# Attention scores as two row tiles of 64, a unit's loads over every fourth partition, and values one unit later

### What does this kernel compute?

```python
q, k, v = norm(x) @ Wq + bq, ctx @ Wk + bk, ctx @ Wv + bv      # (4, 512, 256) seen as (2, 1024, 256)
# 16 heads of 16 channels: heads 0-7 attend within segments of 256 tokens,
# heads 8-15 within segments of 512, over every second token of them (again 256)
scores = einsum('bnqhd,bnkhd->bnhqk', qi, ki) * 16 ** -0.5
o = einsum('bnhqk,bnkhd->bnqhd', softmax(scores), vi)
x = x + (sigmoid(norm(x) @ Wg + bg) * o) @ Wo + bo
x = x + base_swiglu(norm(x)) + top-2 of 8 experts(norm(x))     # 256 -> 704 -> 256
```

### What was edited?

The two heads of a pair become two row tiles: each matmul of the scores takes 64 rows and 256 columns, and the two heads alternate and write to different banks. The zeros in `k_st` and their memsets go. The columns of Wq, Wk and their biases are put in another order before the launch, so that one load brings 4 KB per partition to every fourth partition: 8 loads for a unit where there were 12. Values and row sums of unit u are made in the middle of unit u+1, from eight buffers of probabilities where there were six. ScalarE copies them out of PSUM (`take_values`), and VectorE divides in SBUF, between `maxima_columns` and `maxima_rows`.

```diff
-QBUF, PBUF = 3, 6
+QBUF, PBUF = 3, 8
 def load_unit(u, halves):
-    tab = qk_tab[u].rearrange("j (g r) t -> j r g t", g=PAIRS)
+    tab = qk_tab[u].rearrange("(v j) (r g) t -> j v r (g t)", v=2, g=PAIRS)
     for c in range(2 * halves[0], 2 * halves[1]):
-        rows = slice(2 * HDIM * c, 2 * HDIM * (c + 1))
-        sp.dma_start(q_st[b][rows, :, :].bitcast(F32), tab[2 * (c // 2)]).then_inc(ld_unit[b], 16)
-        for k in range(2):
-            rows = slice(HDIM * (2 * c + k), HDIM * (2 * c + k + 1))
-            sp.dma_start(k_st[b][rows, :, k * SEG:(k + 1) * SEG].bitcast(F32),
-                         tab[1 + 2 * (c % 2)][k * HDIM:(k + 1) * HDIM]).then_inc(ld_unit[b], 16)
+        for dst, src in ((q_st[b], tab[0, c // 2]), (k_st[b], tab[1, c % 2])):
+            sp.dma_start(dst[c:P:4, :, :].rearrange("p g t -> p (g t)").bitcast(F32), src)\
+                .then_inc(ld_unit[b], 16)
...
+def take_values(u):                                   # ScalarE
+    sc.wait_ge(pv_ps, u + 1)
+    if u >= 2:
+        sc.wait_ge(o_ev, u - 1)
+    sc.activation(vsum[u % 2][:, :, :], view(bank[4], 2, SEG), ACT.Copy).then_inc(vsum_rdy, 1)
...
     exps(u, 2)
     exps(u, 3)
+    if u:
+        take_values(u - 1)
     split_high(FRONT_CHUNKS + 2 * u, 0, (FRONT_CHUNKS + 2 * u) // 2)
...
 def scores(u, hp):                                    # TensorE
     for qb in range(2):
-        n = 8 * u + 2 * hp + qb
-        if n >= 2:
-            pe.wait_ge(m_rdy, n - 1)
-        pe.matmul(bank[6 + qb][:, :], q_st[u % QBUF][:, hp, qb * P:(qb + 1) * P],
-                  k_st[u % QBUF][:, hp, :], start=True, stop=True).then_inc(s_ps, 1)
+        for k in range(2):
+            n, rows = 8 * u + 2 * hp + k, slice(64 * k, 64 * (k + 1))
+            if qb == 0 and n >= 2:
+                pe.wait_ge(m_rdy, n - 1)
+            last = pe.matmul(bank[6 + k][:, qb * SEG:(qb + 1) * SEG], q_st[u % QBUF][rows, hp, qb * P:(qb + 1) * P],
+                             k_st[u % QBUF][rows, hp, :], start=True, stop=True)
+            if qb == 1:
+                last.then_inc(s_ps, 1)
 def scores_t(u, hp):
     for kb in range(2):
-        n = 8 * u + 2 * hp + kb
-        if n >= 4:
-            pe.wait_ge(p_rdy, n - 3)
-        for k in range(2):
-            o = bank[n % 4][:, k * SEG:(k + 1) * SEG]
-            keys = slice(k * SEG + kb * P, k * SEG + (kb + 1) * P)
-            pe.matmul(o, k_st[u % QBUF][:, hp, keys], q_st[u % QBUF][:, hp, :], start=True, stop=False)
-            last = pe.matmul(o, pick[:, 2 * hp + k, :], mrow[u % 2][:, :], start=False, stop=True)
-        last.then_inc(st_ps, 1)
+        for maxima in range(2):
+            for k in range(2):
+                n, rows = 8 * u + 2 * hp + k, slice(64 * k, 64 * (k + 1))
+                o = bank[n % 4][:, kb * SEG:(kb + 1) * SEG]
+                if kb == 0 and not maxima and n >= 4:
+                    pe.wait_ge(p_rdy, n - 3)
+                if maxima:
+                    last = pe.matmul(o, pick[rows, hp, :], mrow[u % 2][rows, :], start=False, stop=True)
+                else:
+                    last = pe.matmul(o, k_st[u % QBUF][rows, hp, kb * P:(kb + 1) * P],
+                                     q_st[u % QBUF][rows, hp, :], start=True, stop=False)
+                if maxima and kb == 1:
+                    last.then_inc(st_ps, 1)
...
     scores_t(u, 1)
     if more:
         scores(u + 1, 1)
-    scores_t(u, 2)
+    if u:
+        values(u - 1)
     if more:
         scores(u + 1, 2)
+    scores_t(u, 2)
     scores_t(u, 3)
     if more:
         scores(u + 1, 3)
-    values(u)
-    row_sums(u)
+    if u:
+        row_sums(u - 1)
     if more:
         turn_maxima(u + 1)
+values(UNITS - 1)
+row_sums(UNITS - 1)
...
-def inverse_sums(u):                                  # VectorE
-    ve.wait_ge(pv_ps, u + 1)
-    mark(ve.reciprocal(rinv[:, :], bank[4][:, SEG:2 * SEG]))
 def normalise_values(u):
-    chained()
-    ve.tensor_tensor(attn[:, SEG * u:SEG * (u + 1)], bank[4][:, 0:SEG], rinv[:, :], ALU.mult).then_inc(o_ev, 1)
+    ve.wait_ge(vsum_rdy, u + 1)
+    if u:
+        ve.wait_ge(o_ev, u)
+    step(ve.reciprocal(rinv[:, :], vsum[u % 2][:, 1, :]))
+    ve.tensor_tensor(attn[:, SEG * u:SEG * (u + 1)], vsum[u % 2][:, 0, :], rinv[:, :], ALU.mult).then_inc(o_ev, 1)
...
         maxima_columns(u + 1)
+    if u >= 2:
+        normalise_values(u - 2)
+    if u + 1 < UNITS:
         maxima_rows(u + 1)
-    inverse_sums(u)
+for u in range(UNITS - 2, UNITS):
     normalise_values(u)
```

More of the change, by code:

```diff
@@ L168, in build @@
         q_st = [sb(f"q_st{b}", [P, PAIRS, SEG], F32R) for b in range(QBUF)]
-        k_st = [sb(f"k_st{b}", [P, PAIRS, 2 * SEG], F32R) for b in range(QBUF)]
-        nmax = [sb(f"nmax{h}", [P, 2, GH]) for h in range(2)]
+        k_st = [sb(f"k_st{b}", [P, PAIRS, SEG], F32R) for b in range(QBUF)]
+        nmax = [sb(f"nmax{h}", [P, 2, 2, PAIRS]) for h in range(2)]
         block1 = sb("block1", [P, 2, 2 * HDIM])
-        pT = [sb(f"pT{r}", [P, 2, 2, SEG]) for r in range(3)]
+        vsum = [sb(f"vsum{h}", [P, 2, SEG]) for h in range(2)]
+        pT = [sb(f"pT{r}", [P, 2, 2, SEG]) for r in range(PBUF - 3)]
         over = Zone(route.at, route.end)
         ctx2 = Zone(over.at, over.end).sb("ctx2", [P, NSEG - 2, 2 * D])
-        pT += [over.sb(f"pT{r}", [P, 2, 2, SEG]) for r in range(3, PBUF)]
+        pT += [over.sb(f"pT{r}", [P, 2, 2, SEG]) for r in range(PBUF - 3, PBUF)]
         over = Zone(front0, front0 + 4 * KD * D * 4)
-        pick = over.sb("pick", [P, GH, P], F32R)
+        pick = over.sb("pick", [P, PAIRS, P], F32R)
         mrow = [over.sb(f"mrow{h}", [P, SEG], F32R) for h in range(2)]
@@ L243, in build @@
         consts = sem("consts")
-        pads_rdy = sem("pads_rdy")
         dv = sem("dv")
@@ L267, in build @@
         pv_ps = sem("pv_ps")
+        vsum_rdy = sem("vsum_rdy")
         o_ev = sem("o_ev")
@@ L465, in _ @@
                 if i == 2:
-                    sp.wait_ge(pads_rdy, 1)
                     sp.wait_ge(qk_stored[0], at(qk_stored[0], 32))
@@ L584, in _ @@
                 rsqrt1(h, h)
-            for b in range(QBUF):
-                step(pool.memset(k_st[b][:, :, :].bitcast(F32), 0.0))
-            pool.sem_inc(pads_rdy, 1)
             step(pool.memset(block1[:, :, :], 0.0))
@@ L603, in _ @@
             step(pool.memset(mcol[:, :, :].bitcast(F32), 0.0))
-            pool.tensor_tensor(pick[:, :, :], ident[:, 0:GH].unsqueeze(2).to_broadcast([P, GH, P]),
-                               ident[:, GH:2 * GH].unsqueeze(2).to_broadcast([P, GH, P]), ALU.add).then_inc(picks_rdy, 1)
+            one_of = [ident[:, r:r + PAIRS].unsqueeze(2).to_broadcast([P, PAIRS, P]) for r in (0, PAIRS, 64, 64 + PAIRS)]
+            step(pool.tensor_tensor(pick[:, :, :], one_of[0], one_of[1], ALU.add))
+            for rows in one_of[2:]:
+                step(pool.tensor_tensor(pick[:, :, :], pick[:, :, :].bitcast(F32), rows, ALU.add))
+            pool.sem_inc(picks_rdy, 1)
             def add_bias(s):
@@ L754, in exps @@
                 g = 4 * u + hp
-                for kb in range(2):
-                    n = 2 * g + kb
+                for k in range(2):
+                    n = 2 * g + k
                     sc.wait_ge(st_ps, n + 1)
-                    if kb == 0 and g >= PBUF:
+                    if k == 0 and g >= PBUF:
                         sc.wait_ge(pv_ps, (g - PBUF) // PAIRS + 1)
-                    sc.activation(pT[g % PBUF][:, kb, :, :], view(bank[n % 4], 2, SEG), ACT.Exp).then_inc(p_rdy, 1)
+                    sc.activation(pT[g % PBUF][:, k, :, :], view(bank[n % 4], 2, SEG), ACT.Exp).then_inc(p_rdy, 1)
+            def take_values(u):
[3 more added lines that the diff above has]
+                sc.activation(vsum[u % 2][:, :, :], view(bank[4], 2, SEG), ACT.Copy).then_inc(vsum_rdy, 1)
             for h in range(2):
@@ L772, in _ @@
                 exps(u, 3)
+                if u:
+                    take_values(u - 1)
                 split_high(FRONT_CHUNKS + 2 * u, 0, (FRONT_CHUNKS + 2 * u) // 2)
             split_high(MID0 - 1, 1, (MID0 - 1) // 2)
+            take_values(UNITS - 1)
             def tokens2(s, h):
@@ L933, in scores @@
                 if hp == 0:
-                    pe.wait_ge(ld_unit[u % QBUF], 16 * 12 * (u // QBUF + 1))
+                    pe.wait_ge(ld_unit[u % QBUF], 16 * 8 * (u // QBUF + 1))
                 for qb in range(2):
-                    n = 8 * u + 2 * hp + qb
-                    if n >= 2:
-                        pe.wait_ge(m_rdy, n - 1)
-                    pe.matmul(bank[6 + qb][:, :], q_st[u % QBUF][:, hp, qb * P:(qb + 1) * P],
-                              k_st[u % QBUF][:, hp, :], start=True, stop=True).then_inc(s_ps, 1)
+                    for k in range(2):
[6 more added lines that the diff above has]
+                            last.then_inc(s_ps, 1)
             def turn_maxima(u):
@@ L972, in stream_probs @@
```

(21 more changed lines are left out.)

### What does the profiler show before the change?

The page is one execution under the profiler, slowest core; times in us unless marked ns, Lnnn a source line. Parts: engine busy times, 40 slices in busy tenths (PEclk is TensorE's granted clock), DMA queues, the critical chain, the costliest instruction groups (busy, mean ns, idle before and its releaser), DMA issues.

```text
span 672.8 us, 14425 instructions
## 1 busy us (share of the span) xinstructions
PE 604.2 (90%) x4445; PEld 535.3 (80%) x4446; DVE 390.5 (58%) x824; ACT 257.5 (38%) x519; POOL 252.8 (38%) x204
## 2 busy tenths in 40 slices
PE   1999699898998567989999999999999999999993
PEld 1889466656666445889999998999999999999993
DVE  7674588889784794689996443333333333333331
ACT  1554163535454125443333333433333333333331
POOL 5465234453524452333232223333343434334321
PEclk9999799999999888999999999999999999999996
DMA  7798955799985652757554263782736484712211
GB/s 231 268 294 260 260 144 143 196 273 276 287 258 191 189 150 88 261 170 233 182 169 173 87 257 79 283 290 46 270 65 227 103 294 109 227 31 39 39 17 22
DMA packets 68777, 120.76 MB, mean 179 GB/s; under 512 B 8225, under 2 KB 43553, under 8 KB 68737
## 3 DMA queue, kind: packets, MB, share of 16 engines
q1 hardware_dynamic: 58464, 108.42, 50.5%
q0 software_dynamic: 7488, 10.23, 8.9%
q10 hardware_dynamic: 2784, 1.59, 0.9%
HBM read 73.80 MB, written 46.40 MB: 179 GB/s over the span
## 4 chain that ended last, share of the span: by engine, by line
PE 66%; DVE 20%; issue 4%; DMA 2%; SPq 2%; ACT 2%; ACTq 1%; POOL 0%; POOLq 0%; DVEq 0%
PE bank L1068 11%; PE bank L1069 9%; PE bank L1070 9%; PE bank L1096 6%; PE bank L1099 5%; PE bank L1080 5%; PE bank L1098 4%; PE bank L905 4%; DVE nmax L1334 3%; DVE rinv L1358 3%; PE bank L972 3%; DVE xn L1261 2%; PE bank L939 2%; DVE mcol L1344 2%; PE bank L963 2%
## 5 line engine op out<-in xcount | busy, mean ns | idle before, releaser
L1566 DVE TENSOR_TENSOR act<-sg,bank 128x384 f32<-128x384 f32 x110 | 57.2, 520 | 173.1 <-PE bank L1070 152.6
L580 POOL TENSOR_TENSOR hl<-raw,hl 128x768 fp32r<-128x768 f32 x42 | 77.1, 1836 | 136.9 <-ACT hl L740 136.9
L663 POOL DMA_INDIRECT out<-ye,toki x39 | 61.8, 1585 | 164.9 <-ACT ye L822 128.5
L801 ACT ACTIVATE sg<-bank 128x384 f32<-128x384 f32 x110 | 51.1, 464 | 170.8 <-PE bank L1070 170.8
L1096 PE MATMUL bank<-ring,act_h 128*128 (+1 forms) x330 | 102.6, 311 | 5.2 <-DVE y_s L1591 3.9
L1068 PE MATMUL bank<-ring,xjh 128*128 x312 | 104.1, 334 | 3.5 <-issue 3.2
L1070 PE MATMUL bank<-ring,xjh 128*128 x312 | 100.7, 323 | 0.0
L1069 PE MATMUL bank<-ring,xjl 128*128 x312 | 100.5, 322 | 0.0
L1099 PE MATMUL bank<-ring,act_l 128*128 (+1 forms) x330 | 91.1, 283 | 0.0
L808 ACT ACTIVATE act_h<-bank 128x384 fp32r<-128x384 f32 x110 | 54.1, 492 | 77.5 <-PE bank L1080 77.5
L1098 PE MATMUL bank<-ring,act_h 128*128 (+1 forms) x275 | 77.8, 283 | 0.0
(11 more groups left out here) (179 smaller groups left out, 1180.4 us busy)
## 6 DMA issues: line engine op xcount, KB each, us to landing
split_tab<-hl SPq DMA_DIRECT2D x28, 704.0 KB, 4.0
ring<-split_tab SPq DMA_DIRECT2D x28, 704.0 KB
raw<-L_ffn_exp_wgu SPq DMA_DIRECT2D x32, 352.0 KB, 4.5
q_st<-qk_tab SPq DMA_DIRECT2D x48, 128.0 KB, 4.1
k_st<-qk_tab SPq DMA_DIRECT2D x96, 64.0 KB, 4.1
split_tab<-hl SPq DMA_DIRECT2D x7, 768.0 KB, 4.4
ring<-split_tab SPq DMA_DIRECT2D x7, 768.0 KB
ring<-split_tab SPq DMA_DIRECT2D x7, 640.0 KB
```

The source lines that it names most:

```text
L580: pool.tensor_tensor(hl[r][:, 1, :], raw[r][:, :], hl[r][:, 0, :].bitcast(F32), ALU.subtract).then_inc(lo_rdy, 1)
L663: pool.indirect_dma_start(out[:, :], bass.IndirectOffsetOnAxis(toki[:, t:t + 1], 0), ye[t % DEEP][:, :], None, compute_op=ALU.add).then_in ...
```

### How fast was the old version?

| | |
|---|---|
| median of three runs | 674.41 us |
| profiled execution, its own time | 674.83 us |
| its span | 672.8 us |
| PE (TensorE) busy | 604.2 us, 90% |
| DVE (VectorE) busy | 390.5 us, 58% |
| ACT (ScalarE) busy | 257.5 us, 38% |
| POOL (GpSimd) busy | 252.8 us, 38% |
| DMA | 120.76 MB, mean 179 GB/s |

### Did it help?

Change in run time: -2.3%.

The changed kernel takes 659.77 us (median of four runs, 658.65 to 661.31) where the kernel before took 674.79 us beside it: a ratio of 0.977, with a 95% interval of 0.974 to 0.979, or 15.0 us less.

The account below looks back on a forecast made before the run. VectorE was taken to set the attention's pace. A new unit of 10.1 us, or 11.4 if the product waits, was put at 10.8: 1 us less in 11 units, less 0.5 at the end, gives 664 us, between 652 and 678.

Parts of the forecast that it names:

- The casts: Attention, VectorE: the two small casts into the columns of maxima, 1.81 and 1.20 us in the middle unit, shrink towards 0.35 us.
- 2.65 us of a unit are a collision: Attention unit of the kernel before: 2.65 us of VectorE's casts are a collision with GpSimd's split, not work.
- The row tiles alone buy little, TensorE isn't the engine that ends last: Score matmuls on TensorE: issue halves if two of 64 rows run at once, but this alone buys little.
- The size: Attention: 1 us less in each of 11 units, less 0.5 us for the copy at the end; about 664 us.
- The count of the new unit: VectorE's attention unit: reductions 5.2, three gaps, casts 0.35, transposes 0.5, reciprocal 1.75, product and copy 0.85; about 10.1 us.
- the three gaps: VectorE, between pairs of a unit: about 0.5 us each, since each pair now waits for both banks.
- the transposes: Term of the new attention unit on VectorE's path: 0.5 us.
- The ends: End of the attention: 0.5 us taken off the gain for the copy at the end.
- The strongest way to the other side: Attention: casts still meet a split, reciprocal and product delay maxima rows; unit 12.4 us, kernel 680 us; slower 0.18.
- The loads: Loads for the attention units: larger loads take nothing off the path.

### Why the prediction came out near the time, and which steps failed

**The main cause.** The kernel gained 15.0 us because a unit of the attention, a loop through VectorE and TensorE, fell from 11.84 us (11.44 in the last units) to 10.02 us. Two things had to change at once for it: the two small casts of the maxima came clear of GpSimd's split of the experts' weights and of the addition behind it (0.35 us for both, from 3.0), and the score matmuls ran in pairs as row tiles. Each one taken back took the whole gain with it. With the split moved back onto the casts, and TensorE's work as it was, the kernel took 686.6 us, and the one unit in which both casts were hit while the clock held took 12.09; with full matmuls of 128 rows in the same order it took 677.3 us, and a unit 11.73; the changed kernel takes 659.8. Freeing the casts alone in the kernel before, by holding the split back until they were done, gave 673.3 us and a unit of 11.44. The third change, a unit's values in the middle of the next unit, is worth less: with them back at the unit's own end a unit took 10.63 to 10.69 us where the clock held. That kernel took 682.3 us, because the clock did not hold in most of its units. Row tiles without the new order, in the kernel before, were not run.

**The casts: right.** The forecast was that two casts of 174 ns at best, which took 1.81 and 1.20 us in the middle unit, would shrink to 0.35 us, since the split now waits on ScalarE behind the copy of the values. Their medians are 175 ns each. Before, the first ran beside the split, and the second beside the addition that follows the split on GpSimd. The Trainium skill, "SBUF — State Buffer", section "SBUF: two separate sides", calls the port pair that GpSimd shares with some of VectorE's instructions, those with two inputs in SBUF among them, an exclusive lock: whichever starts first has it for the whole instruction, and the other is fully blocked. The traces agree: the cast that started 0.03 us after the split ended with it (1.82 us both).

**"2.65 us of a unit are a collision": true, but mostly not on the path.** The prediction took VectorE for the engine that sets the pace of the kernel before. With the casts freed there and nothing else, VectorE waited 2.79 us for the transposes, which stood behind 3.7 us of values and row sums on TensorE, and a unit fell by 0.4 us only. TensorE was just behind VectorE; the collision hid it. In the new order the same collision is all on the path: casts that took 1.96 us more made the unit 1.97 us longer.

**"The row tiles alone buy little, TensorE isn't the engine that ends last": this step failed.** The reason was wrong, and the sum had no term for the tiles. In the new order TensorE's transposed scores of two pairs (1.05 us) and the values (1.86 us) stand between one set of maxima rows and the next set of scores that VectorE reduces. With full matmuls the transposed scores of two pairs take 2.00 us, VectorE's waits for TensorE grow from 2.07 to 3.78 us, and the unit is 11.73 us. The tiles are worth 17.5 us (677.3 to 659.8), more than the whole gain. As for the tiles alone, in the new order but without the freed casts they did buy nothing: 12.09 us a unit. The Trainium skill, "TensorEngine Tiling (Array Packing)", section "Key Properties", says that different tiles can load weights and multiply in parallel. The trace agrees: here two matmuls of 64 rows issue in 0.12 us, and two of 128 rows in 0.24.

**The size: too small, and the near hit is in part luck.** The count of the new unit was 10.1 us and the unit is 10.02, but two of its terms were off and cancelled: the three gaps, put at 0.5 us each, are 2.07 us in all, and the transposes, put at 0.5 us, ran beside the reciprocal and cost nothing. The prediction then went to 10.8, half way to a unit in which VectorE's product (values times reciprocal) waits for the split. That wait did not come: the product started 0.11 us before the split, and it was the split that grew (2.02 us, from 1.83). So from the third on a unit fell by 1.46 us in the mean, where 1 us was put down. The ends cost more than the 0.5 us put down for them. The first maxima rows come 2.71 us later, since the first scores start 0.86 us later and each pair of the first unit waits for both banks to be reduced (0.68 us a time); and the end is 2.13 us longer, with the values and row sums of two units behind the last maxima rows where there had been one unit's. Against these stand 5.08 us of the first unit, which the forecast did not look at. So 664 was forecast and 659.8 measured.

**The strongest way to the other side** was a unit in which the casts still meet a split, 12.4 us and 680 us. Built, the unit was 12.09 us where the clock held and 13.4 where it did not, and the kernel took 686.6: the mechanism was right, and the clock, which the forecast left out, added 1.3 us to most units.

**The loads: off the path of the middle units, as forecast, but near it.** TensorE waits for a unit's loads in the later units, up to 1.38 us, within the time in which it waits for VectorE anyway; only one unit grew by it, to 10.16 us. In the first unit of the kernel before TensorE did wait for loads, 2.63 us, which the forecast left out. The changed kernel has no such wait, but as it comes to these scores at the same time, 78.66 us, nothing shows that the larger loads took it off. With the matmuls of one head issued ahead of the other's, units ran in 9.54 us, and the gain went into waits of up to 2.44 us for loads in later units and a spell of the lower clock; the kernel took 660.0 us.

### What carries over to other kernels?

When two engines take turns in a loop, ask of a stretched instruction on one of them what the other does meanwhile: removing the stretch alone brought 0.4 of 2.65 us here, and more came only with a shorter turn of the other engine. Before an order is changed, write down the loop from one result back to itself through all engines, and count every matmul that it passes; an engine that waits now can be on the path in the new order. And where VectorE and GpSimd both work in SBUF, what releases the long GpSimd instruction decides which short VectorE instruction pays for it: one call moved on ScalarE made some 26 us here, a part of them by the lower clock.

### What did the runs show of the hardware that I had not expected?

- Row tiles ran beside each other even where the program issued all four matmuls of one tile before the first of the other: the sixteen transposed matmuls of two pairs still took 1.05 us, in pairs, and the second tile's first matmul started 13 ns after the first tile's first. So here their order in the program did not have to alternate.
- The reciprocal, which reads SBUF, is not held up by GpSimd: it took 1.74 us while a split ran from 190.82 to 192.82 us. The product of two SBUF operands is: 1.20 us at worst in the changed kernel, beside a split, where it takes 0.42 us alone.
- TensorE's clock fell to its lower level, 1.2 GHz, for part of a unit in several of these orders, and not in all units of the same order. In one of the changed kernel's eight middle units (11.32 us for 10.02) it fell within 0.6 us after a wait of 1.49 us for the maxima rows; in three others, after the same wait (1.48 us), it held. With the casts hit again it fell in seven of eight, where TensorE waits 0.9 to 1.9 us before the transposes and 1.6 us after them; with full matmuls, which wait 1.44 us for the maxima rows, in no middle unit.
